# A graph attention stage: 6-tile group first, one-tile gather batch, general branch inside the stage

**Trace summary.** How to read it: one execution, slowest core, us unless ns; L and a number is a source line. 1 busy time by engine, 2 the same in 40 slices (tenths; PEclk the granted TensorE clock), 3 DMA queues, 4 the chain that set the end, 5 groups by cost and what they waited for, 6 DMA issues and landing times.

```text
span 2117.6 us, 27305 instructions
## 1 busy us (share of the span) xinstructions
PE 1757.5 (83%) x8553; PEld 1460.9 (69%) x8553; DVE 1028.4 (49%) x2646; ACT 481.4 (23%) x929; POOL 1534.7 (72%) x1634
## 2 busy tenths in 40 slices
PE   3799999999899899898387878888878887888885
PEld 2687877888777777787266766666767666666664
DVE  7822222222222222222256676766666766666765
ACT  1122222222222212222022232222222222222221
POOL 6777777777777777776677777777777777777760
PEclk9999999999999999999578889987788988888987
DMA  6566666666665666564445555555555555555540
GB/s 162 138 191 158 169 169 164 161 163 165 161 163 163 159 163 165 158 164 123 117 127 144 131 141 138 141 138 144 133 135 143 141 138 135 141 136 144 136 124 16
DMA packets 300080, 307.04 MB, mean 145 GB/s; under 512 B 190805, under 2 KB 248061, under 8 KB 299934
## 3 DMA queue, kind: packets, MB, share of 16 engines
q0 software_dynamic: 77424, 214.93, 37.5%
q1 hardware_dynamic: 220796, 88.50, 16.2%
q10 hardware_dynamic: 1714, 1.84, 0.5%
HBM read 277.61 MB, written 27.45 MB: 144 GB/s over the span
## 4 chain that ended last, share of the span: by engine, by line
PE 28%; DVE 15%; issue 3%; POOL 3%; ACT 2%; DMA 0%; DVEq 0%; POOLq 0%
PE bank L1063 23%; DVE arena L1117 3%; POOL arena L968 3%; PE bank L1031 2%; PE bank L1024 1%; DVE arena L1105 1%; DVE bank L1203 1%; DVE arena L1209 1%; DVE arena L1207 1%; ACT L1077 1%; DVE arena L1231 1%; DVE arena L1229 1%; DVE bank L1226 1%; ACT bank L1085 1%; DVE arena L1153 1%
## 5 line engine op out<-in xcount | busy, mean ns | idle before, releaser
L968 POOL DMA_INDIRECT arena<-xp_dram,srcT x831 | 788.0, 948 | 271.0 <-issue 238.2
L335 POOL DMA_INDIRECT arena<-in_x,arena x782 | 743.3, 951 | 248.8 <-issue 223.9
L1063 PE MATMUL bank<-arena 128*128 128x264 f32 x2622 | 738.5, 435 | 37.7 <-DVE arena L1117 37.7
L571 PE MATMUL bank<-arena 128*128 128x257 f32 x2524 | 635.0, 387 | 23.0 <-DMA arena<-in_x,arena 22.7
L1063 PEld LDWEIGHTS bank<-arena 128*128 128x128 f32 x2622 | 540.3, 216 | 141.3 <-issue 45.6
L571 PEld LDWEIGHTS bank<-arena 128*128 128x128 f32 x2524 | 459.7, 192 | 86.6 <-DMA arena<-in_x,arena 22.8
L736 DVE TENSOR_TENSOR arena<-bank,arena 128x312 f32<-128x312 f32 x196 | 94.6, 484 | 574.0 <-PE bank L571 573.8
L1117 DVE TENSOR_TENSOR arena<-arena,bank 128x1280 f32<-128x1280 f32 x167 | 244.8, 1466 | 0.0
L514 PE MATMUL bank<-ident,arena 128*128 128x128 f32 x294 | 61.5, 291 | 72.5 <-ACT arena L639 37.9
L506 PEld LDWEIGHTS bank<-v_edge,arena 128*128 128x128 f32 x832 | 109.2, 192 | 5.5
L514 PEld LDWEIGHTS bank<-ident,arena 128*128 128x128 f32 x294 | 35.0, 145 | 106.5 <-ACT arena L627 50.5
(11 more groups left out here) (175 smaller groups left out, 1588.5 us busy)
## 6 DMA issues: line engine op xcount, KB each, us to landing
arena<-in_edge_attr SPq DMA_DIRECT2D x51, 512.0 KB, 4.9
arena<-adst_dram SPq DMA_DIRECT2D x896, 1.0 KB
arena<-xp_dram,srcT POOLq DMA_INDIRECT x831, 2.9
arena<-in_x,arena POOLq DMA_INDIRECT x782, 2.9
arena<-seg_dram SPq DMA_DIRECT2D x56, 192.0 KB
xp_dram<-arena SPq DMA_DIRECT2D x49, 132.0 KB
x_bias_dram<-arena SPq DMA_DIRECT2D x49, 128.0 KB, 2.4
x_beta_dram<-arena SPq DMA_DIRECT2D x49, 128.0 KB, 2.8
```

Source lines behind the costliest of these rows:

```text
L335: nc.gpsimd.indirect_dma_start(out=ring[:, r, t % BATCH, 0:D], out_offset=None, in_=x[:, :], in_offset=bass.IndirectOffsetOnAxis(ap=src0[: ...
L571: last = nc.tensor.matmul(SUM[c % 2][:, 0:D + 1], strips[:, t % STRIPS, at:at + P], ring[:, r, t % BATCH, 0:D + 1], start=(t == OPENS0[c]) ...
L968: nc.gpsimd.indirect_dma_start(out=rows[:, t % HELD, :], out_offset=None, in_=xp_dram[:, :], in_offset=bass.IndirectOffsetOnAxis(ap=srcT[: ...
L1063: last = nc.tensor.matmul(SUM[c % 2][:, 0:XROW], strips1[:, t % SPAN_TILES, at:at + P], rows[:, t % HELD, :], start=(t == OPENS[c]), stop= ...
```

**Starting point.**

| | us |
|---|---|
| median of 3 runs | 2109.72 (2109.71 to 2110.55) |
| profiled execution, its own time | 2119.19 |
| its span, first to last instruction | 2117.6 |
| first gather of stage 1 starts | 1014.7 |
| last gather of stage 1 starts | 2054.7 |
| last sum of stage 1 starts | 2101.2 |

**Task.**

```
alpha = leaky_relu(a_src[src] + a_dst[dst] + a_edge, 0.2)
m     = segment_max(alpha, dst);   ea = exp(alpha - m[dst])
out   = segment_sum(xp[src] * ea / segment_sum(ea)[dst], dst)
x     = layernorm(x + layernorm(x + out + bias) * gamma + beta)
```

**Modification.** COUNT is now [6, 15, 15, ...]: the group of 6 tiles comes first, and group q starts at START[q] = 0, 6, 21, 36, ... Ring slots are shifted by 9 (`held`), so a group never wraps. Positions of the chain are kept relative to START, except the first weighing, which is issued at -4 directly behind the copy of the weights. Because START % 5 is 1 and strips are still built at t % 5 = 1, strips are now built at positions -15, -10 and -5 of a group (before: -14, -9 and -4, there behind the step and the weighing of the same position). Each group's gathers are batched as 1, 4, 5, 5 tiles, with 20 semaphores; its logits wait for its own batches and the one-tile batch of the next, 16 tiles. The first group has 6 tiles, its chain 7, and it is weighed in two pieces of three. The wrap matrix of the exchange gets one version for a preceding group of 6 and one for 15.

The general part is now four functions called at the end of each engine's program in stage 1, inside the same block; its body additionally waits for the last stores when it is taken. Its own block and barrier are gone. Its semaphores are allocated for the whole kernel.

```diff
+        COUNT = [USED % SPAN_TILES] + [SPAN_TILES] * (USED // SPAN_TILES)
+        SKIPPED = SPAN_TILES - COUNT[0]
+        START = [sum(COUNT[:q]) for q in range(len(COUNT))]
+        def held(t):
+            return (t + SKIPPED) % HELD
+        batches, pieces = [], []
+        for q in range(FRONTS1):
+            first, end = START[q], START[q] + COUNT[q]
+            edges_of = [first, first + 1, *range(first + STEP, end, STEP), end]
+            batches += [(a, b - a) for a, b in zip(edges_of, edges_of[1:])]
+            size = STEP if COUNT[q] == SPAN_TILES else -(-COUNT[q] // 2)
+            pieces += [(q, a, min(size, end - a)) for a in range(first, end, size)]
...
-        HOT, TURN_HOT, COPY_HOT, LOOK_UP, LOGITS, TURN_LOGITS, SCAN, EXCHANGE, BELOW, POWERS, TURN_BACK, WEIGHTS, WEIGH = \
-            0, 1, 2, 3, 4, 5, 6, 7, 8, 9, 10, 11, 12
+        HOT, TURN_HOT, COPY_HOT, LOOK_UP, LOGITS, TURN_LOGITS, SCAN, EXCHANGE, BELOW, POWERS, TURN_BACK, WEIGHTS = \
+            -15, -14, -13, -12, -11, -10, -9, -8, -7, -6, -5, -4
+        WEIGH_AHEAD, BEFORE = 4, 15
...
+                for t in range(USED):
+                    if t in batch_at:
+                        n = batch_at[t]
+                        wait(pool, summed, t + batches[n][1] - HELD)
...
+                general_pool(pool)
...
+                def gathered_through(q, end):
+                    for begin, _ in batches:
+                        if START[q] <= begin < end:
+                            n = batch_at[begin]
+                            dve.wait_ge(gathered[n % SEMS1], landed[n])
...
-                    if k == WEIGH:
-                        weigh(3 * q)
-                    if t >= 0 and t % SPAN_TILES in (1, 6):
-                        b = 3 * (t // SPAN_TILES) + (1 if t % SPAN_TILES == 1 else 2)
-                        if STEP * b < USED:
-                            weigh(b)
+                    q = front_at(t, WEIGHTS)
+                    if q is not None:
+                        keep_weights(q)
+                        weigh(*pieces[piece_at[START[q]]])
+                    n = piece_at.get(t + WEIGH_AHEAD)
+                    if n is not None and pieces[n][1] != START[pieces[n][0]]:
+                        weigh(*pieces[n])
...
-        with ExitStack() as phase:
-            g0, g1 = General(phase, "general0"), General(phase, "general1")
...
-            @block.vector
-            def _(dve):
+            def general_dve(dve):
...
                 with dve.If(is_general(dve) != 0):
+                    for p in range(2):
+                        dve.wait_ge(out_stored[p], 16 * ((BLOCKS - p + 1) // 2))
...
+                general_dve(dve)
```

More of the change, by code:

```diff
@@ new lines, in gnn_kernel @@
+            taken[0] = 0
+            acc = carve(3, ACC)
+            nodes, node_row, spare = carve(ACC), carve(XROW), carve(4 * ROWS)
+            tile_index = carve(2).bitcast(i32)
+            at_dst, mixed, best, m_new, m_old, exps = (carve(HEADS) for _ in range(6))
+            found = carve(HEADS + 1)
+            lowest = carve(ACC // P * HEADS)
+            reused = taken[0]
+            node_hot = carve(ACC)
+            taken[0] = reused
+            gx, gxT, gstaged, gz, gx1, gx1T = carve(D), carve(D), carve(3 * P), carve(D), carve(D), carve(D)
@@ L1434, in _, with general_pe @@
                     every_block(pool, final)
-            @block.tensor
-            def _(pe):
+            def general_pe(pe):
                 def node(b, n):
@@ L1465, in _ @@
                 with pe.If(is_general(pe) != 0):
+                    for p in range(2):
+                        pe.wait_ge(out_stored[p], 16 * ((BLOCKS - p + 1) // 2))
                     g0.spread_bases(pe)
@@ L1507, in _ @@
                 with act.If(is_general(act) != 0):
+                    for p in range(2):
+                        act.wait_ge(out_stored[p], 16 * ((BLOCKS - p + 1) // 2))
                     act.wait_ge(g0.added, SPANS * TILES + 2)
@@ L1635, in _, with due, front_at @@
                     every_block(dve, final)
+            block = phase.enter_context(nc.Block())
+            closes_at = {CLOSES[c]: c for c in range(BLOCKS)}
+            def due(t, lag):
+                return closes_at.get(t - lag)
+            begins_at = {first: q for q, first in enumerate(START)}
+            def front_at(t, lag):
+                return begins_at.get(t - lag)
+            @block.gpsimd
+            def _(pool):
+                for t in range(USED):
+                    if t in batch_at:
+                        n = batch_at[t]
+                        wait(pool, summed, t + batches[n][1] - HELD)
+                    nc.gpsimd.indirect_dma_start(
+                        out=rows[:, held(t), :], out_offset=None, in_=xp_dram[:, :],
+                        in_offset=bass.IndirectOffsetOnAxis(ap=srcT[:, t:t + 1], axis=0),
+                    ).then_inc(gathered[n % SEMS1], 16)
+                general_pool(pool)
```

747 lines of the change are left out of this document (374 added, 373 removed).

**Forecast.** The stage was taken as bound by gathers at times, by the VectorE, ScalarE and TensorE chain at others. Stage -11.5 us (13.8 in the profile) and end -5.0 from 2109.72 gave 2093.2, forecast 2094 us, range 2087 to 2105.

**Outcome.** Change in run time: -0.59%.

The changed kernel takes 2100.23 us (median of 6 runs, 2098.0 to 2102.97), the kernel before beside it 2110.62 us (6 runs, 2109.71 to 2118.59): a ratio of 0.9941, 95% interval 0.9928 to 0.9955. By the medians that is 10.4 us less; the forecast said 2094 us, 16 less. In two later sets of runs the ratio was 0.9948 (0.9931 to 0.9965; 2103.03 against 2113.61 us) and 0.9924 (0.9905 to 0.9944; 2103.47 against 2119.51 us).

What follows compares the result with a forecast made beforehand.

Steps and rivals of the forecast that it cites:

- The end, -5.0 us: End of program: without a second block and barrier, each engine's branch is covered by other waits; -5.0 us, bounds -0.9 to -5.0.
- The 108 ns branch (rival 5): End of program: with a 108 ns compare-and-branch the second block is worth 1.4 us; 3.6 us less gain, 2097.6; no chance given.
- The first sum: Start of the stage: first sum near 1050.3 us, before 1051.20; taken as -1 us, bounds 0 to -8.
- The last logits: End of the stage: the last group's logits come near 2062 us; after 2068 would show the prediction wrong.
- The lag s = 3.6: Last group's logits behind the last row's landing at 2058.4 us: 7.1 less 3.5 gives 3.6 us, bounds 0.5 to 9.
- The lookahead, 4 x 1.253: Logits where gathers bind: they wait for tile p+26 instead of p+30, four gathers fewer, -5.0 us there.
- The order of strips and weighings, -3.5 us: VectorE's chain: strips mostly covered by waits, first weighing earlier; 3.5 us saved over 47 groups, bounds loss 5 to gain 15.
- From the profile to plain runs: Stage gain of 13.8 us in the profile, cut to 11.5 for plain runs, whose median is 9.5 us below it.
- end and lookahead alone: Whole kernel: only end and lookahead gain, the longer last group eating what the beat gives; 2099.7 us, chance 0.2.
- Only the end: Stage: the chain binds throughout in plain runs, so lookahead and order give nothing; 2104.7 us, chance 0.15.
- The gathers' floor: Stage: everything at the gathers' pace, s = 0.5 and strips fully covered; -17 and -5, 2088 us, chance 0.15.
- The slower case: Strip at -10 between logits and scans, exposed in all 56 groups, costs 30 us; 2123 us, chance 0.05.

Runs made afterwards that it cites:

- before_again: The kernel before, unchanged, profiled a second time: 2110.25 us, where its first profiled execution took 2119.19 us.
- batch_five: The changed kernel with gather batches of five throughout instead of a one-tile batch per group: 0.9972 of the kernel before, 2110.12 against 2115.89 us.
- old_order: The changed kernel with VectorE's earlier order (strips behind weights and weighings, first weighing at -3): 0.9944 of the kernel before, 2104.73 us.
- groups_only: The changed kernel with the general branch back in a second block of its own behind the stage: 0.9963 of the kernel before, 2105.49 us.
- warm: The changed kernel with transposes that nobody reads put ahead of three TensorE waits, in groups with long waits: 0.9923 of the kernel before, 2102.88 us.
- six_last_plain: The changed kernel with the group of 6 tiles last and the earlier order on VectorE: 0.9942 of the kernel before, 2107.47 us.
- hot_early: The changed kernel with the hot matrix built five positions earlier (-20 instead of -15), behind an added wait: 0.9938 of the kernel before, 2103.7 us.

**Why the prediction was right, and where it was off.**

In the main the mechanism held: the end and the stage both gave time, the rest stayed. The end was right to the tenth in the traces. Of the stage, one term is not borne out (the order), and the step from one profile to plain runs was sized wrong. Against the profiled execution of before its sum was 2100.4 us, and the three profiles of after took 2098.2, 2102.1 and 2104.4. The forecast of 2094 was 6 to 9 us under the medians of after, which lie inside the range.

- **The end, -5.0 us.** Right: 5.0 in both pairs of traces. The cover that it named held, with 0.3 us to spare where it had said 0.7. TensorE's branch takes 3.44 us, beside 3.65 in the earlier trace rows.
- **The 108 ns branch (rival 5).** The branch instruction of VectorE takes 72 ns itself, but its drain comes 3.3 us after it; TensorE's is recorded with 3.44 us. The figure of the Trainium skill, "Advanced Engine Details and Errata", section Control Flow Timing, about 108 ns for a compare-and-branch, is thus near to VectorE's instruction, but neither to TensorE's nor to the way to the next instruction. The rule of the Trainium skill, "Runtime: NRT & Kernel Launch", Instruction fetch mechanics, that a taken branch outside the fetched pages must first fetch its target, agrees with the 3.3 and 3.4 us here. The DMA packets of the trace fit it: one instruction packet of 16 KB at 2084.2, within TensorE's branch (2083.2 to 2086.6), and two of 8 KB at 2092.8 and 2093.7, between VectorE's branch and its drain. Had the short figure held for the whole, the second block would have cost 1.4 us by the prediction's estimate. The measured cost is 5.0.
- **The first sum.** 1050.3 predicted, 1047.65 measured. The logits of group 1 began at 1043.46, not 1045.6. Of the 2.1 us, 0.6 is an earlier start of the gathers. The other 1.6 is the landing: tile 19 of before landed 4.4 us after its gather's start, tile 21 of after 2.8, and the prediction had added two gathers to the late one. It took 1 us for the start and kept it inside its reckoning of the end. The first sum stands 33.5 us behind the first gather and stood 36.1 to 36.5 behind it with the old groups (36.1 in before_again). Of the 3 to 8 us that the stage gives against before_again, 2.6 are thus there at the first sum.
- **Gathers unchanged, 1.253 us.** Right (1.252).
- **The last logits.** 2062 predicted; 2059.0, 2062.9 and 2065.4 in three traces. The lag s = 3.6 was measured at 2.2, 5.3 and 6.5. That it falls among them is in part luck. Its 7.1 was a trend of 1.4 us per 17 groups through three groups of that one profile, where the lag in truth goes up and down (14.1 at group 47, 7.3 at 51), and 3.5 was taken off for the order. What the prediction saw rightly is the shift of the pattern: group 8 stands at 0.5 us in all three. Its landings were read wrong besides: the 2.9 us of the earlier trace rows count from the gather's start and not from its end, so rows mostly land 1 us earlier than in its formula (the last row, 3.7 us after its start, by chance does not).
- **Logits to last sum, 15.2 + 10.6 = 25.8 us.** 25.4 in all three traces of after.
- **The lookahead, 4 x 1.253.** Right in size (batch_five: 0.003, some 6 us, and 5.1 us at the first sum). The prediction put it in the places where gathers bind; the trace shows it first at the start of the stage.
- **The order of strips and weighings, -3.5 us.** This term is not borne out. The sign of the two waits was right: the first tile's fell from 35.8 to 18.8 (I had said below 15) and the hot matrix's rose from 37.8 to 50.7. The step that went wrong was to let "most" of the 2.07 us come back and keep 0.3 to 1.6 in each group: by old_order TensorE's waits are the same in all (187.6 and 190.0 us), and no gain in time can be told. The intervals still allow one of this size.
- **From the profile to plain runs.** This is the step that cost most. The stage's 13.8 us were cut to 11.5 for plain runs. In the first set the total was 10.4, less 5.0 for the end: 5.4 us. The prediction had taken its last sum of after from the last gather, s and the 25.8 us, and so from nothing that is peculiar to the first profile but s: 2087.8 at its end, and 2084.8 to 2091.1 measured. Its last sum of before, 2101.6, was that profile's, and before_again has it 8.8 us earlier, 5.8 of it lag. 13.8 less 8.8 is 5.0, near the 5.4. The prediction's own way out, 10.0, let the lag of after go down together with that of before, and it doesn't: 2.2 to 6.5 us in three profiles. So the forecast cut the stage's gain by 2.3 us for plain runs where some 8 were due, and that is nearly the whole miss.

**Of the rivals**, "end and lookahead alone", 2099.7 us, was the nearest to the measured 2100.2, and old_order fits its mechanism, that the two orders cost the same, without showing it. "Only the end" (2104.7) is refuted by groups_only, 0.9963. "The gathers' floor", 2088, was not reached: the last lag is 2 us and more. The slower case, the strip exposed in front of the scans, did not come: TensorE waits 26.7 us for scans at the exchange against 22.2 before, 4.5 us and not 30.

**What stays open.** The gain depends on the set: 10.4, 10.6 and 16.0 us. It is the kernel before that moves (medians of 2110.6, 2113.6, 2115.9 and 2119.5 us, after 2100.2 to 2103.5); in the last set its median is that of the slow profile, and the gain of 16.0 is near what the prediction had for it. Its runs there go from 2114.66 us at a granted clock of 0.920 to 2125.66 at 0.907. The later sets ran on three different chips, and whether that matters is not known. A reason at hand is that a stage at the gathers' pace takes up slow stretches of TensorE, as warm showed in the other direction; that the slow stretches differ between executions is shown, what makes them differ isn't. How the rest of the stage's gain, behind the first sum, is shared between the lookahead and the place of the group of 6 is open as well.

**What to carry to other kernels.**

Where two bounds lie within 1% of each other, the largest wait of the list may be worth nothing: the order of strips moved 12 us of waits between two lines and the early hot matrix 50, and neither moved the time measurably. Measure the distance to the second bound first, by leaving work of the one out (here 4 to 9 us of some 1040). And take a second profile of the kernel before: the prediction's largest miss was one execution's slow clock, 9 us over the median of its set, taken for a property of the kernel.

**What was not expected of the hardware.**

- After a wait of TensorE of the same length (2.61 and 2.52 us), at the same place of the same program, matmuls ran at 0.36 us each in one execution and 0.23 in the other. In the stage 359 to 432 of 2622 sum matmuls (272 in warm) take some 650 ns instead of 386, in 41 to 47 stretches (31 in warm). Waits of TensorE of 1.5 us or more often stand shortly ahead of them, but a kernel has more such waits than stretches (71 and 41 in after), so a wait alone doesn't decide it. Between two executions of before the stage's end differed by 9 us.
- Transposes put into the waits raised the granted clock from 0.920 to 0.939 and took 25 us from the sum matmuls' time. The effect is real, though not worth anything here.
- The gathers' pace was 1.252 to 1.253 us in most runs and 1.255 in four (six_last_plain, warm, hot_early, batch_five), which also began them at about 1017 instead of 1014 to 1016 us: 2 us over 831 gathers, with no reason in their code that I know.
